# A graph network on one core: edge sums stored by rank with two carry lanes, node stages that gather two rows per index, and resident indices and coefficients

## The chip, the cores and the metric

The kernel runs on one core of one Trainium2 chip. The metric is the device time in microseconds. TensorE (PE) multiplies matrices, VectorE (DVE) and ScalarE (ACT) work on elements, GpSimd (POOL) issues the gathers, SyncE (SP) the plain loads and stores. All engines take their instructions in order and wait for one another by semaphores.

## The reference

50000 nodes with 128 features, 50000 edges sorted by destination, each edge with one of 8 types. Two relational convolutions, a layer norm, graph attention with 8 heads, a feed-forward block with two batch norms, and a last layer norm. Cut to what matters:

```python
h = x @ W_emb + b_emb
node_norm = ...            # 1 / count of the highest edge type that ends in the node
for l in range(2):
    W = einsum('rb,bdf->rdf', w_coe[l], bases[l])      # 8 types out of 4 bases
    msg = einsum('nd,rdf->rnf', h, W)[etype, src] * node_norm[dst]
    h = relu(bn(segment_sum(msg, dst) + h @ self_loop[l]))
x = layernorm(x + h)
Q, K, V = x @ Wq, x @ Wk, x @ Wv                       # 8 heads of 16
ex = exp(clip(sum(Q[dst] * K[src]) / 4, -5, 5))
out = segment_sum(V[src] * ex, dst) / segment_sum(ex, dst)
y = batch_norm(x + out @ Wo + bo)
x = layernorm(x + batch_norm(y + relu(y @ W1 + b1) @ W2 + b2))
```

All in float32.

## The kernel before

The stages run one after the other. Small ones set up: `const` loads, `arr` turns the edge lists so that a column is a tile of edges, `place`, `fold` (weights), `count` (edges per node, by one-hot matmuls in half precision over 396 tiles), `idx` (the table row at which each node's sum stands). Then `conv0`, `node0`, `conv1`, `node1`, `att`, `proj`, `ffn`, `fin`.

The **edge stages** (`conv0`, `conv1`, `att`) walk over 396 tiles of 127 edges and one carry lane, four tiles a step, 99 steps. POOL gathers each tile's source rows by an index column (`conv_src`; in `att` also the rows of q by destination), TensorE turns them and multiplies by the four bases, DVE and ACT combine the four products with each edge's coefficients into `conv_val`. The matrix `conv_same` (edges of equal destination) then sums within the tile on TensorE: DVE makes it by comparing, lane by lane, the destinations in a row against those in a column, which TensorE turns before that from `conv_out` (L789). The sum of a tile's last destination goes by ACT into the carry lane of the next tile, and each tile's 128 rows of sums go to the table `sums` (in `att`: `att`), of which a destination's last edge row holds the whole sum. In the conv stages DVE also copies index columns for the step (L700, L704, L705) and makes the coefficients from the edge types (L707 to L716).

The **node stages** (`node0`, `node1`, `proj`) walk over groups of 512 nodes, 4 per partition: 97 full groups and a tail with 84 partitions, 97.66 in all. Per group POOL makes four gathers of 128 rows of the table by `node_idx` (`gather_groups`, L986), a copy of a column of `start_i`. In `node0` DVE finds each node's normalizer from the 8 type counts beside the sums by a chain of eight operations (L1113 to L1120), TensorE multiplies the group's own rows and adds the bias of each type; the bias comes by turning a 128x8 tile per row (`node_typed`), two matmuls of 8 rows, and one bfloat16 matmul of `shift`. DVE scales and adds (L1099).

`timeline(...)` writes each engine's program as a software pipeline: parts of a step stand at different depths, four buffers (`U`), a hardware loop with peeled ends. The order on each engine is written out by hand.

## Time and profile before

| | us |
|---|---|
| median of 3 runs | 4693.46 |
| lowest and highest run | 4682.75, 4697.83 |
| profiled execution, device time by its span | 4690.0 |
| `count` and `idx` | 158.7 and 8.4 |
| `conv0`, `conv1` | 563.8, 565.4 |
| `node0`, `node1` | 695.7, 558.2 |
| `att`, `proj` | 1013.5, 506.5 |
| `ffn`, `fin` | 347.3, 212.0 |

A row of a stage gives busy time by engine. TensorE is busy 80% of the span, POOL 56%, DVE 59%, ACT 39%. A busy TensorE at a granted clock of 0.50 does half the work per microsecond of one at 1.00.

### The profile page before, as it was taken

The page shows a single profiled execution, that of the slowest core. Times are in us where ns is not written, and L with a number is a line of the kernel's source. Part 1 is how long each engine was busy: PE and PEld are TensorE (multiplying, and loading weights), DVE is VectorE, ACT ScalarE, POOL GpSimd, SP SyncE. Part 2 cuts the span into 40 slices and gives each one's busy share as a digit, 9 for nine tenths or more (in the row PEclk, how much of TensorE's full clock was granted, in tenths as well). Part 3 has the DMA queues.
Part 4 walks back from the last instruction along what each step waited for, and adds up shares of the span by engine and source line. Part 5 has one row for each costly group of instructions (what it writes and reads, how often), then busy time and mean ns, then how long its engine had stood idle before and what let it go on. Part 6 is the DMA issues. An engine that isn't in the chain of part 4 may idle for free. (4 is left out here: it accounts for less than half of the span.)

```text
span 4690.0 us, 83826 instructions
## 1 busy us (share of the span) xinstructions
PE 3728.9 (80%) x15695; PEld 2407.3 (51%) x15695; DVE 2774.6 (59%) x11833; ACT 1842.8 (39%) x5527; POOL 2618.7 (56%) x2770
## 2 busy tenths in 40 slices
PE   3499998999998999976666566666665666689999
PEld 1155555666665555555656344444443444444456
DVE  6989997444444999977665233333333444456677
ACT  0056664222222666656655222222222222234468
POOL 0076665555554666657766577777775777700000
PEclk8999998666666999989988577666666788799999
DMA  0033333444453333358999222222222567944489
GB/s 23 2 94 98 97 98 96 116 116 121 118 114 79 95 94 94 97 154 258 247 228 216 79 81 81 81 79 81 81 81 80 149 160 156 157 141 154 153 308 370
DMA packets 435147, 601.15 MB, mean 128 GB/s; under 512 B 72889, under 2 KB 228796, under 8 KB 435096
## 3 DMA queue, kind: packets, MB, share of 16 engines
q1 hardware_dynamic: 346776, 416.61, 26.4%
q0 software_dynamic: 88320, 183.99, 21.3%
q8 instruction: 16, 0.26, 0.0%
q14 instruction: 35, 0.29, 0.0%
HBM read 365.62 MB, written 234.70 MB: 128 GB/s over the span
## 5 line engine op out<-in xcount | busy, mean ns | idle before, releaser
L986 POOL DMA_INDIRECT node_ag<-sums,node_idx x784 | 749.4, 956 | 493.9 <-DVE node_z L1099 204.0
L764 PE MATMUL conv_mul_ps<-bases,conv_xT 128*128 128x512 f32 x1584 | 817.5, 598 | 4.9 <-issue 3.4
L671 POOL DMA_INDIRECT conv_xg<-in_x,conv_src x396 | 374.2, 945 | 393.1 <-DVE conv_src L700 282.0
L807 PEld LDWEIGHTS conv_sum_ps<-conv_val,conv_same 128*128 128x128 f32 x1584 | 281.9, 188 | 443.8 <-ACT conv_val L820 339.0
L693 DVE SCALAR_TENSOR_TENSOR conv_part<-conv_mul_ps,conv_coe,conv_part 128x128 f32<-128x128 f32 x1584 | 457.1, 343 | 56.7 <-ACT conv_part L742 56.0
L671 POOL DMA_INDIRECT conv_xg<-h,conv_src x396 | 373.8, 944 | 195.4 <-issue 129.0
L876 POOL DMA_INDIRECT att_qg<-q,att_dsti x396 | 373.6, 943 | 150.1 <-issue 115.2
L986 POOL DMA_INDIRECT proj_ag<-att,proj_idx x392 | 372.3, 950 | 145.9 <-issue 104.6
L900 DVE TENSOR_TENSOR att_qk<-att_qg,att_kv_ps 128x512 f32<-128x512 f32 x99 | 68.1, 687 | 635.5 <-PE att_kv_ps L957 635.5
L876 POOL DMA_INDIRECT att_xg<-x,att_src x396 | 373.7, 944 | 120.7 <-issue 101.5
L742 ACT ACTIVATE conv_part<-conv_mul_ps,conv_coe 128x128 f32<-128x128 f32 x792 | 290.8, 367 | 245.5 <-PE conv_mul_ps L764 244.6
L1006 PE MATMUL node_mul_ps<-loop,node_hT 128*128 128x128 f32 x1568 | 379.8, 365 | 0.0
L957 PE MATMUL att_kv_ps<-qkv,att_xT 128*128 128x256 f32 x792 | 358.0, 549 | 0.7 <-ACT att_xT L940 0.7
L807 PE MATMUL conv_sum_ps<-conv_val,conv_same 128*128 128x136 f32 (+1 forms) x1584 | 329.6, 290 | 3.6 <-ACT conv_val L820 2.4
L1006 PEld LDWEIGHTS node_mul_ps<-loop,node_hT 128*128 128x128 f32 x1568 | 282.2, 239 | 75.9 <-issue 48.9
L1099 DVE SCALAR_TENSOR_TENSOR node_z<-node_ag,node_top,node_mul_ps 128x128 f32<-128x128 f32 x392 | 110.0, 343 | 350.2 <-PE node_mul_ps L1006 350.2
L807 PE MATMUL att_sum_ps<-att_val,att_same 128*128 128x136 f32 x792 | 244.6, 405 | 84.1 <-ACT att_val L820 83.4
L995 PE MATMUL node_hT_ps<-ident,node_ht 128*128 128x128 f32 (+1 forms) x784 | 173.7, 363 | 145.3 <-DMA node_ht<-h 137.7
L807 PEld LDWEIGHTS att_sum_ps<-att_val,att_same 128*128 128x128 f32 x792 | 178.2, 272 | 185.8 <-ACT att_val L820 121.5
L940 ACT COPY att_xT<-att_xT_ps 128x512 f32<-128x512 f32 x99 | 58.0, 586 | 529.5 <-PE att_xT_ps L968 529.5
L1005 PE MATMUL node_mul_ps<-bias,node_typedT 8*128 8x128 f32 (+1 forms) x784 | 261.6, 426 | 0.0
L748 ACT COPY conv_xT<-conv_xT_ps 128x512 f32<-128x512 f32 x198 | 115.9, 585 | 365.5 <-PE conv_xT_ps L774 354.7
(241 smaller groups left out, 7774.7 us busy)
## 6 DMA issues: line engine op xcount, KB each, us to landing
sums<-conv_out SPq DMA_DIRECT2D x99, 272.0 KB
att<-att_out SPq DMA_DIRECT2D x99, 272.0 KB
sums<-conv_out SPq DMA_DIRECT2D x99, 256.0 KB
node_ht<-in_x SPq DMA_DIRECT2D x97, 256.0 KB
h<-node_hs SPq DMA_DIRECT2D x97, 256.0 KB, 3.0
node_ht<-h SPq DMA_DIRECT2D x97, 256.0 KB
node_xt<-in_x SPq DMA_DIRECT2D x97, 256.0 KB
x<-node_x SPq DMA_DIRECT2D x97, 256.0 KB, 5.1
```

What stands on the lines that cost most here:

```text
L671: pool.indirect_dma_start(out=xg[s.h][:, u, :], out_offset=None, in_=nodes, in_offset=bass.IndirectOffsetOnAxis(ap=src4[s.h][:, u:u + 1], ...
L693: nc.vector.scalar_tensor_tensor(into, mul_ps[u][:, b, :], coe[s.h][:, u, b:b + 1], part[:, u, b - 1, :], ALU.mult, ALU.add)\
L742: nc.scalar.activation(part[:, u, 0, :], mul_ps[u][:, 0, :], ACT.Copy, scale=coe[s.h][:, u, 0:1])\
L748: nc.scalar.copy(slot(xT, s)[:, :, :], xT_ps[:, :, :]).then_inc(xT_set, 1)
L764: nc.tensor.matmul(mul_ps[u][:, :, :].rearrange("p b d -> p (b d)"), slot(xT, s)[:, u, :], basis, start=True, stop=True).then_inc(mul, 1)
L807: nc.tensor.matmul(sum_ps[:, PLACE[u], 0:width], same[s.h][:, u, :], slot(val, s)[:, u, :], start=True, stop=True)\
L876: pool.indirect_dma_start(out=into[s.h][:, u, :], out_offset=None, in_=rows, in_offset=bass.IndirectOffsetOnAxis(ap=idx[s.h][:, u:u + 1], ...
L957: kv = nc.tensor.matmul(slot(kv_ps, s)[:, u, :], slot(xT, s)[:, u, :], c.qkv[:, D:], start=True, stop=True)
L986: pool.indirect_dma_start(out=into[s.h][0:s.p, j, :], out_offset=None, in_=table, in_offset=bass.IndirectOffsetOnAxis(ap=idx4[s.h][0:s.p, ...
L995: last = nc.tensor.transpose(ps[:, j * s.p:(j + 1) * s.p], rows[0:s.p, j, :], c.ident[0:s.p, 0:s.p])
L1005: nc.tensor.matmul(ps[0:s.p, j, :], typedT[:, j * s.p:(j + 1) * s.p], c.bias8[:, :], start=False, stop=False)
L1006: last = nc.tensor.matmul(ps[0:s.p, j, :], hT[:, j * s.p:(j + 1) * s.p], c.loop[:, layer, :], start=False, stop=j == JN - 1)
```

## The change

Tiles hold 126 edges and two carry lanes, 400 tiles in 100 steps. A tile stores its sums by rank: `rank_edges` numbers each tile's distinct destinations, and `conv_same` compares the lane number with the rank, so that no destinations are turned. The ranks leave two nodes 2i and 2i+1 in neighbouring rows of the table. `weigh_edges` computes once, for all tiles, rank, eight coefficients (two layers) and eight type flags, which lie in `edge` (17 numbers per edge); conv steps copy four tiles of it. `find_pairs` takes the place of `count` and `idx`: float one-hot matmuls give, per pair of nodes, its table row and two flags. The node stages make two gathers a group, each of 128 indices and two rows per index; where the first node of a pair has no edges, `shift_pairs` moves its row to the second by a predicated copy. `node0` takes one transpose and one matmul of 33 rows over 512 columns for the biases, and a chain of seven operations. `proj` multiplies by the flags of existing nodes. POOL's programs of all these stages are written out without a loop, and take their index columns straight from the resident lists.

```diff
+def unrolled(full, tail, body):
+
+    for k in range(full + (1 if tail else 0)):
+        body(Step(U, k // U, k % U, P if k < full else TAIL_P))
 
...
+                .then_inc(hot_set, 1)
+            dve.wait_ge(hot_set, 1)
+            n = LAYERS * BASES
+            for r in range(TYPES):
+                for l in range(LAYERS):
+                    for b in range(BASES):
+                        k = l * BASES + b
+                        into = c.edge[:, :, COE + k]
+                        w = c.coe[:, l, r * BASES + b:r * BASES + b + 1]
+                        if r == 0:
+                            nc.vector.tensor_scalar(spare[k][:, :], c.edge[:, :, KIND + r], w, None, ALU.mult).then_inc(chain, 1)
+                            continue
+                        dve.wait_ge(chain, (r - 1) * n + k + 1)
+                        of, to = (spare[k][:, :], into) if r % 2 else (into, spare[k][:, :])
+                        nc.vector.scalar_tensor_tensor(to, c.edge[:, :, KIND + r], w, of, ALU.mult, ALU.add).then_inc(chain, 1)
...
                     dve.wait_ge(binned, after(s, U))
+                    t = s.k * UT
+                    nc.vector.tensor_tensor(hot_p[s.h][:, :, :], mid(c.iota[:, 0:P], UT), bc(c.place_p[:, bass.ds(t, UT)], P),
+                                            ALU.is_equal)
                     for u in range(UT):
-                        t = s.k * UT + u
-                        nc.vector.tensor_scalar(hot_p[s.h][:, u, :], c.iota16[:, 0:P],
-                                                c.place_p[:, bass.ds(t, 1)], None, ALU.is_equal)
-                        last = nc.vector.tensor_scalar(hot_f[s.h][:, u, :], c.iota16[:, :],
-                                                       c.place_f[:, bass.ds(t, 1)], None, ALU.is_equal)
+                        col = bass.ds(t + u, 1)
+                        last = nc.vector.tensor_scalar(hot_f[s.h][:, u, :], c.iota[:, :], c.place_f[:, col], c.first[:, col],
+                                                       ALU.is_equal, ALU.mult)
                     last.then_inc(hot, 1)
...
-            def body(at):
-                if s := at(0):
-                    pool.wait_ge(x_turned, after(s, U))
-                    pool.wait_ge(src_set, after(s))
-                    pool.sem_inc(pace, 1)
-                    for u in UP:
-                        pool.indirect_dma_start(out=xg[s.h][:, u, :], out_offset=None, in_=nodes,
-                                                in_offset=bass.IndirectOffsetOnAxis(ap=src4[s.h][:, u:u + 1], axis=0))\
-                            .then_inc(gathered[s.h], 16)
-            timeline(pool, STEPS, False, 1, body)
+            def body(s):
+                pool.wait_ge(x_turned, after(s, U))
+                pool.sem_inc(pace, 1)
+                for u in UP:
+                    t = tile_columns(s) + u
+                    pool.indirect_dma_start(out=xg[s.h][:, u, :], out_offset=None, in_=nodes,
+                                            in_offset=bass.IndirectOffsetOnAxis(ap=c.src_i[:, t:t + 1], axis=0))\
+                        .then_inc(gathered[s.h], 16)
+            unrolled(STEPS, False, body)
...
-                if s := at(0):
-                    wait_indices_used(dve, gathered, s, UT)
-                    nc.vector.tensor_copy(src4[s.h][:, :], c.src_i[:, bass.ds(tile_columns(s), UT)]).then_inc(src_set, 1)
                 if s := at(1):
-                    t = bass.ds(tile_columns(s), UT)
-                    dve.wait_ge(dst_turned, after(s, U))
-                    nc.vector.tensor_copy(in4[s.h][:, :], c.in_f[:, t])
-                    nc.vector.tensor_copy(out4[s.h][:, :], c.out_f[:, t]).then_inc(dst_set, 1)
-
-                    nc.vector.tensor_tensor(hot[s.h][:, :, :], bc(c.typ_f[:, t], TYPES), mid(c.iota[:, :], UT),
-                                            ALU.is_equal).then_inc(hot_set, 1)
-                    w = c.coe[:, layer, :].rearrange("p (r b) -> p b r", b=BASES)
-                    dve.wait_ge(hot_set, after(s))
-                    for u in range(UT):
-                        last = nc.vector.tensor_tensor(prod[:, u, :, :], mid(hot[s.h][:, u, :], BASES), w, ALU.mult)
-                    last.then_inc(prod_set, 1)
-                    dve.wait_ge(scaled, after_tile(s, 0, U))
-                    dve.wait_ge(prod_set, after(s))
-                    nc.vector.tensor_reduce(coe[s.h][:, :, :], prod[:, :, :, :], X, ALU.add).then_inc(coe_set, 1)
+                    dve.wait_ge(summed, after_tile(s, 0, U))
+                    dve.sem_inc(pace_edge, 1)
+                    nc.vector.tensor_copy(edge4[s.h][:, :, :], c.edge[:, bass.ds(tile_columns(s), UT), :])\
+                        .then_inc(edge_set, 1)
                 if s := at(3):
                     dve.wait_ge(summed, after_tile(s, 0, 2))
                     if width > D:
-                        nc.vector.tensor_copy(slot(val, s)[:, :, D:], hot[s.h][:, :, :])
+                        nc.vector.tensor_copy(slot(val, s)[:, :, D:], edge4[s.h][:, :, KIND:])
                     combine(s, UP[0:2], 0)
                 if s := at(2):
-                    compare_targets(nc, dve, s, dst_ps, in4, same, summed, dst_turned, same_set)
+                    compare_ranks(nc, c, dve, s, edge4[s.h][:, :, 0], same, edge_set, same_set)
...
-def turn_targets(nc, c, pe, s, out4, dst_set, dst_ps, same_set, dst_turned):
-
...
-    for u in UP:
-        last = nc.tensor.transpose(dst_ps[:, u, :], out4[s.h][:, u:u + 1].to_broadcast([P, P]), c.ident[:, :])
-    last.then_inc(dst_turned, 1)
...
+def compare_ranks(nc, c, dve, s, rank4, same, rank_set, same_set):
+
+    dve.wait_ge(rank_set, after(s))
+    nc.vector.tensor_tensor(same[s.h][:, :, :], mid(c.iota[:, 0:P], UT), bc(rank4, P), ALU.is_equal).then_inc(same_set, 1)
 
...
-def gather_groups(pool, table, into, idx4, idx_set, used, gathered, pace):
-
-    def body(at):
-        if s := at(0):
-            pool.wait_ge(used, after(s, U))
-            pool.wait_ge(idx_set, after(s))
-            pool.sem_inc(pace, 1)
-            for j in range(JN):
-                pool.indirect_dma_start(out=into[s.h][0:s.p, j, :], out_offset=None, in_=table,
-                                        in_offset=bass.IndirectOffsetOnAxis(ap=idx4[s.h][0:s.p, j:j + 1], axis=0))\
-                    .then_inc(gathered[s.h], 16)
-    timeline(pool, FULL, True, 1, body)
+def gather_groups(pool, c, table, into, used, gathered, pace):
+
+    def body(s):
+        pool.wait_ge(used, after(s, U))
+        pool.sem_inc(pace, 1)
+        for a in range(JN // 2):
+            pair = into[s.h][0:s.p, 2 * a:2 * a + 2, :].rearrange("p j d -> p (j d)")
+            idx = c.pair_i[0:s.p, s.k * 2 + a:s.k * 2 + a + 1]
+            pool.indirect_dma_start(out=pair, out_offset=None, in_=table,
+                                    in_offset=bass.IndirectOffsetOnAxis(ap=idx, axis=0)).then_inc(gathered[s.h], 16)
+    unrolled(FULL, True, body)
+
+
+GATHERS = JN // 2
+
+
+def shift_pairs(nc, c, dve, s, ag, skip2, width, gathered, shifted):
+
+
+    dve.wait_ge(gathered[s.h], landed(s, GATHERS))
+    nc.vector.tensor_copy(skip2[:, :], c.skip[:, bass.ds(s.k * 2, 2)]).then_inc(shifted, 1)
+    dve.wait_ge(shifted, 3 * s.k + (1 + 3 * s.u))
+    dve.sem_inc(shifted, 1)
+    rows = ag[s.h][0:s.p, :, :].rearrange("p (a b) d -> p a b d", b=2)
+    nc.vector.copy_predicated(rows[:, :, 1, :], bc(skip2[0:s.p, :], width), rows[:, :, 0, :])\
+        .then_inc(shifted, 1)
+    dve.wait_ge(shifted, 3 * s.k + (3 + 3 * s.u))
 
 
 def turn(nc, c, ps, rows, s):
...
-def multiply_rows(nc, c, layer, ps, hT, s, typedT=None):
-
-
-    nc.tensor.matmul(ps[0:s.p, :, :], c.ones16[:, 0:s.p], c.shift16[:, layer, :, :], start=True, stop=False)
+def multiply_rows(nc, c, layer, ps, hT, s):
+
+
     for j in range(JN):
-        if typedT is not None:
-            nc.tensor.matmul(ps[0:s.p, j, :], typedT[:, j * s.p:(j + 1) * s.p], c.bias8[:, :], start=False, stop=False)
         last = nc.tensor.matmul(ps[0:s.p, j, :], hT[:, j * s.p:(j + 1) * s.p], c.loop[:, layer, :], start=False,
...
@@ -1053,11 +1106,14 @@
                     pe.wait_ge(copied, after(s))
                     pe.wait_ge(typed_copied, after(s))
                     pe.wait_ge(scaled, after(s, 4))
-                    multiply_rows(nc, c, 0, mul_ps[s.h], slot(hT, s), s, slot(typedT, s)).then_inc(mul, 1)
+                    nc.tensor.matmul(mul_ps[s.h][0:s.p, :, :], slot(typedT, s)[0:KINDS, 0:s.p], c.bias[:, :, :],
+                                     start=True, stop=False)
+                    multiply_rows(nc, c, 0, mul_ps[s.h], slot(hT, s), s).then_inc(mul, 1)
                 if s := at(2):
...
-                    turn(nc, c, slot(typedT_ps, s), typed[s.h], s).then_inc(typed_turned, 1)
+                    nc.tensor.transpose(slot(typedT_ps, s)[:, 0:s.p], typed[s.h][0:s.p, :], c.ident[0:s.p, 0:s.p])\
+                        .then_inc(typed_turned, 1)
...
+                    chain(nc.vector.scalar_tensor_tensor(key[0:p, :, :], counts, 0.0, keys, ALU.is_gt, ALU.mult))
+                    chain(nc.vector.tensor_tensor(key[0:p, :, :], key[0:p, :, :], counts, ALU.add))
+                    chain(nc.vector.tensor_reduce(top_i[0:p, :], key[0:p, :, :], X, ALU.max))
+                    chain(nc.vector.tensor_scalar(low_i[0:p, :], top_i[0:p, :], KEY - 1, None, ALU.bitwise_and))
+                    chain(nc.vector.tensor_scalar(top[0:p, :], low_i[0:p, :], 1.0, None, ALU.max))
                     chain(nc.vector.reciprocal(top[0:p, :], top[0:p, :]))
-                    nc.vector.tensor_copy(c.norm[0:p, bass.ds(s.k * JN, JN)], top[0:p, :])
+                    chain(nc.vector.tensor_tensor(norm[s.h][0:p, :], top[0:p, :], some, ALU.mult))
```

POOL in conv0, node0 and conv1 (`conv_xg` the gathered rows of nodes, `node_ag` the gathered sums, `sums` the table). Before, two of the loop's steps in node0:

```order
L983 REGISTER_ALU
L986 DMA node_ag<-sums,node_idx 128x136 x4
L982 REGISTER_ALU
L983 REGISTER_ALU
L986 DMA node_ag<-sums,node_idx 128x136 x4
```

After, the whole of three stages:

```order
L744 DMA conv_xg<-in_x,src_i 128x128 x400
L736 UNCONDITIONAL_BRANCH
L111 ISA
L1082 UNCONDITIONAL_BRANCH
L1025 DMA node_ag<-sums,pair_i 128x272 x194
L1025 DMA node_ag<-sums,pair_i 84x272 x2
L1081 UNCONDITIONAL_BRANCH
L111 ISA
L737 UNCONDITIONAL_BRANCH
L744 DMA conv_xg<-h,src_i 128x128 x400
```

The four gathers of a group have become two of twice the width, and all gathers of a stage stand in one line without a loop.

VectorE in conv0's loop, from the end of one step's combining on (`conv_hot`, `conv_prod`, `conv_coe` are type flags, products and coefficients). Before:

```order
L700 COPY conv_src<-src_i 128x4
L704 REGISTER_ALU
L704 COPY conv_in<-in_f 128x4
L705 REGISTER_ALU
L705 COPY conv_out<-out_f 128x4
L707 REGISTER_ALU
L707 TENSOR_TENSOR conv_hot<-typ_f,iota 128x32
L710 REGISTER_ALU
L712 TENSOR_TENSOR conv_prod<-conv_hot,coe 128x32 x4
L714 REGISTER_ALU
L716 TENSOR_REDUCE conv_coe<-conv_prod 128x16
```

After:

```order
L774 COPY conv_edge<-edge 128x68
L777 ISA
L779 COPY conv_val<-conv_edge 128x4x8
L761 REGISTER_ALU
L766 SCALAR_TENSOR_TENSOR conv_part<-conv_mul_ps,conv_edge,conv_part 128x128
```

Nine instructions on data have become one copy of 68 numbers; the copy of the flags and the combining follow as before.

TensorE in node0's loop, one step (`node_mul_ps` the sums of rows and biases, `node_hT` the turned rows). Before:

```order
L1002 MATMUL node_mul_ps<-shift,ones 128x512
L1005 MATMUL node_mul_ps<-bias,node_typedT 128x128
L1006 MATMUL node_mul_ps<-loop,node_hT 128x128
L1005 MATMUL node_mul_ps<-bias,node_typedT 128x128
L1006 MATMUL node_mul_ps<-loop,node_hT 128x128
L1005 MATMUL node_mul_ps<-bias,node_typedT 128x128
L1006 MATMUL node_mul_ps<-loop,node_hT 128x128
L1005 MATMUL node_mul_ps<-bias,node_typedT 128x128
L1006 MATMUL node_mul_ps<-loop,node_hT 128x128
L1059 REGISTER_ALU
L995 MATMUL node_typedT_ps<-ident,node_typed 8x128 x4
```

After:

```order
L1109 MATMUL node_mul_ps<-bias,node_typedT 128x512
L1057 MATMUL node_mul_ps<-loop,node_hT 128x128 x4
L1115 MATMUL node_typedT_ps<-ident,node_typed 128x128
L1049 MATMUL node_hT_ps<-ident,node_ht 128x128 x4
L1109 MATMUL node_mul_ps<-bias,node_typedT 128x512
```

One matmul of 512 columns stands ahead of the four rows' own, and the flags are turned in one piece instead of four.

## Rows read from the trace of the kernel before

**Rows 1.** Windows, one per stage; their columns stand in the first line.

```profile
core 0: us, PE busy (x) PEld busy (x) DVE busy (x) ACT busy (x) POOL busy (x), PEclk, DMA share, GB/s
...
227.60:791.40 563.80, 550.25 (x2376) 323.52 (x2376) 508.96 (x2278) 342.26 (x1286) 374.21 (x396) 0.98 0.36 95
791.40:1487.10 695.70, 675.28 (x2450) 450.01 (x2450) 285.29 (x1470) 165.07 (x294) 369.64 (x392) 0.61 0.46 113
...
2052.50:2610.70 558.20, 360.06 (x2450) 326.60 (x2450) 354.68 (x1666) 329.57 (x784) 379.77 (x392) 0.89 0.90 230
2610.70:3624.20 1013.50, 651.28 (x2376) 440.47 (x2376) 352.81 (x1288) 231.32 (x990) 747.35 (x792) 0.68 0.29 79
3624.20:4130.70 506.50, 313.80 (x1372) 221.74 (x1372) 213.23 (x784) 115.07 (x197) 372.33 (x392) 0.81 0.71 155
```

**Rows 2.** Timeline of TensorE, the transposes of one conv0 step; start, duration, idle before.

```profile
505.52 0.60 PE L789 MATMUL conv_dst_ps<-ident,conv_out 128*128 128x128 f32 x4
505.96 0.60 PE L774 MATMUL conv_xT_ps<-ident,conv_xg 128*128 128x128 f32 x4
```

**Rows 3.** Timeline of POOL in att, inside the loop.

```profile
3000.08 0.94 POOL L876 DMA_INDIRECT att_xg<-x,att_src  x1 [0.30 <-issue]
3001.33 0.94 POOL L876 DMA_INDIRECT att_qg<-q,att_dsti  x1 [0.30 <-issue]
```

**Rows 4.** Timeline of POOL in proj, outside the loop: a gather of the tail, 84 rows.

```profile
4116.36 0.93 POOL L986 DMA_INDIRECT proj_ag<-att,proj_idx  x1 [0.30 <-issue]
```

**Rows 5.** Waits in node0: engine, line, waited for; total, times, longest us.

```profile
DVE node_z L1099 <- PE node_mul_ps L1006: 350.2, 98, 5.9
```

**Rows 6.** Timeline of TensorE in node0, a slow step.

```profile
1101.28 0.79 PE L1005 MATMUL node_mul_ps<-bias,node_typedT 8*128 8x128 f32 x2
...
1106.93 1.06 PE L995 MATMUL node_typedT_ps<-ident,node_typed 128*8 128x128 f32 x4
...
1108.90 0.60 PE L1002 MATMUL node_mul_ps<-shift,ones 128*128 128x512 bf16 x1
```

**Rows 7.** Windows in node0, two that follow each other.

```profile
836.70:840.10 3.40, 3.40 (x19) 2.49 (x20) 0.65 (x5) 0.38 (x1) 2.48 (x4) 1.00 0.65 195
840.10:850.30 10.20, 10.15 (x35) 6.51 (x32) 5.09 (x25) 2.88 (x6) 4.89 (x6) 0.50 0.37 92
```

**Rows 8.** Waits in proj.

```profile
DVE proj_den L1330 <- DMA proj_ag<-att,proj_idx: 277.4, 98, 7.0
```

**Rows 9.** Timeline of VectorE in the stage arr: copies of 396 elements.

```profile
31.96 0.56 DVE L290 COPY dst_f<-arr_pt 128x396 f32<-128x396 f32 x1
32.44 0.56 DVE L291 COPY typ_f<-arr_pt 128x396 f32<-128x396 f32 x1
```

**Rows 10.** Timeline of VectorE in node0, one step.

```profile
1107.18 1.12 DVE L1099 SCALAR_TENSOR_TENSOR node_z<-node_ag,node_top,node_mul_ps 128x128 f32<-128x128 f32 x4 [4.59 <-PE node_mul_ps L1006]
1108.22 0.17 DVE L1113 TENSOR_SCALAR node_rank<-node_ag 128x32 f32<-128x32 f32 x1
...
1110.12 0.18 DVE L1123 TENSOR_TENSOR node_typed<-node_ag,node_top 128x32 f32<-128x32 f32 x1
```

**Rows 11.** Timelines of TensorE at half clock, in node1 and in proj.

```profile
2070.11 1.92 PE L1006 MATMUL node_mul_ps<-loop,node_hT 128*128 128x128 f32 x8
2071.90 0.83 PE L995 MATMUL node_x1T_ps<-ident,node_x 128*128 128x128 f32 x4
...
3820.45 1.92 PE L1357 MATMUL proj_mul_ps<-proj_oT,wo 128*128 128x512 f32 x2
3822.16 1.06 PE L1361 MATMUL proj_mul_ps<-ident,proj_xb 128*128 128x128 f32 x4
```

**Rows 12.** Timeline of VectorE in node1, one step.

```profile
2300.31 1.12 DVE L1243 SCALAR_TENSOR_TENSOR node_z<-node_ag,node_norm,node_mul_ps 128x128 f32<-128x128 f32 x4 [0.80 <-DMA node_ag<-sums,node_idx]
...
2304.02 0.20 DVE L1236 COPY node_idx<-start_i 128x4 int32 x1
```

**Rows 13.** Lines by form in att: count, busy, mean ns, idle before.

```profile
L876 POOL DMA_INDIRECT att_xg<-x,att_src x396 | 373.7, 944 | 120.7 <-issue 101.5 <-DVE att_dsti L891 18.9 <-DVE att_qk L900 0.3
```

481 lines of the change are left out of this document (265 added, 216 removed).

## The prediction

> **What bounds the kernel now.** I read the stages first, by windows cut where one stage ends, and then asked of each large stage which engine the others wait for. The profiled execution spans 4690.0 us; the median of the runs is 3.5 us above it, so the sum below is made against 4690.0 and 3.5 is added at the end. In the table the reader is to compare busy time with the stage: conv0 is TensorE (550 of 564 us), conv1 the same instructions again; node0 is TensorE too (675 of 696), but at a mean granted clock of 0.61; in node1 and proj no engine is near full; att has POOL at 747 of 1014 [rows 1].
>
> Inside a conv step TensorE goes from matmul to matmul, and between two steps stand two sets of four transposes, of the targets and of the gathered rows; a set takes 505.96 − 505.52 = 0.44 us [rows 2]. POOL's gathers start 1.248 us apart (0.94 busy, 0.30 idle) however long the loop waits elsewhere [rows 3]. That is a floor of 4.99 us for four gathers (a conv step, a node group) and of 9.98 for eight (an att step: 99 × 9.98 = 988 of 1014 us). The tail's gathers, which stand outside the loop and have 84 rows, take the same 0.93 us [rows 4].
>
> In node0 VectorE waits 350 us for TensorE [rows 5]. One of its slow steps has 5.65 us of bias and loop matmuls and 1.97 us for eight transposes [rows 6]; the clock there alternates between 3.4 us at 1.00 and 10.2 at 0.50 [rows 7], so part of the cost is the clock itself. proj waits 277 us for its gathers [rows 8].
>
> **Setup stages.** Counting goes at VectorE's pace, 158.7/396 = 0.40 us per tile by the stage's time. find_pairs has per step one 128x512 comparison (about 0.6 by the 0.48 us of a 396-element copy) and four two-operation comparisons of 196 elements; these have no row in float, and lie between 0.23 (half the copy's length, [rows 9]) and the old 0.40. VectorE's steps are then 1.55 to 2.2 us, and TensorE's four float matmuls of 196 columns fit beside them (4 × 196/512 × 0.86 = 1.31, with 0.86 as half of the 1.71 below); I take 1.55, 100 steps and 5 us of closing chain: 160 against count's and idx's 167, −7 (bounds −30, TensorE alone, and +58). weigh_edges is new: 64 chained instructions over 400 elements, at the copy's 0.48 or, strided, a little more: 64 × 0.485 = 31, and a one-hot over 3200 elements, 3.9 by the same rate: +35 (34 to 40). rank_edges replaces place_edges with about twenty instructions of 400 to 504 elements, twelve transposes and a matmul: 20 × 0.48 + 3 × 0.44 + 0.9 and some waits, less place's 3.7: +10. Eight further loads and one transposed table less: about +2. Sum **+40**.
>
> **conv.** Each step loses one set of transposes, 0.44 us, on the engine that sets the pace; 99 × 0.44 = 43.6, and a hundredth step costs 5.1: 563.8 − 43.6 + 5.1 = 525, both stages **−77**. The VectorE work that goes (three index copies, the one-hot, four products and a reduction) was beside TensorE and gives nothing; the 128x68 copy that comes is hidden likewise, VectorE being busy 509 of 564 us before and less after. If the step falls to 5.09, POOL's 4.99 is next: 100 × 4.99 + 16 = 515 is the lower bound. The upper one is 535 a stage, if only half of the transposes' time is recovered.
>
> **att.** POOL has no slack, and 100 steps gather 800 times instead of 792: 8 × 1.248 = **+10**.
>
> **node stages in common.** Two gathers a group take POOL 2.50 us instead of 4.99, if a gather of two table rows per index costs POOL what one of one row does. No row shows a wider one: bounds are 1.248 and, by bytes, 0.30 + 2 × 0.945 = 2.19 us. The nearest rows speak for the first, since fewer rows took no less [rows 4] and the instruction has 128 indices either way. The bytes stay: half the gathers of twice the length, beside loads and stores that leave DMA at 0.46 in node0 and 0.71 in proj; only node1's 0.90 is near a limit, and there a delay is in the upper bound. SP's issues don't change. VectorE pays: a copy of two flags (0.2) with a wait, and copy_predicated over 2x136 or 2x128, which no row shows. Behind its wait for the gather stand, in the same queue, the rest of this group's links and the next group's scalings, for which TensorE's four accumulators and ScalarE wait. It writes 256 elements or 272: lower bound 0.31 (by the rate of the copy in [rows 9]), upper 0.85 (three inputs read at less than half that rate); taken 0.42, the rate of the copy and a fixed part, since it is nearest to a copy.
>
> **node0.** VectorE's own step now: four scalings 1108.22 − 1107.18 = 1.04, then nine links in 1.90, 0.21 each [rows 10]. After: 1.04 + 0.22 + 0.42 + 1.90 = 3.57. TensorE loses six of eight K=8 bias matmuls, the bf16 shift matmul and three of the eight transposes. The rest at half clock, each from such a stretch: eight loop matmuls without bias between them 1.79, one float matmul of 512 columns 1.71 [rows 11], five transposes 5/8 × 1.97 = 1.23: 4.73, and about half of it at full clock. So VectorE bounds the step at full clock (3.57), TensorE at half (4.73). How much of the time each holds I choose between neighbours: node1, whose TensorE is idle a third of the time, has a mean of 0.89; att has 0.68 [rows 1]. Taken 0.80, full for 0.6 of the time: 1/(0.6/3.57 + 0.4/4.73) = 3.96 us a group; with 97.66 groups and five steps of filling (in each stage an estimate, by how far its engines stand apart in the pipeline), 387 + 19 = 406: **−290**. Bounds: 3.57 throughout, 368; the clock at 0.61 as now (full for 0.22 of the time, 4.41 a group), 450; half clock throughout, 481.
>
> **node1.** VectorE's own step is 2304.22 − 2300.31 = 3.91 [rows 12]; beside it POOL's 4.99 and loads that keep DMA at 0.90 made 5.41 on average. An index copy goes (0.11), flags, wait and predicated copy come (0.75): 4.6; with some of the waiting for loads kept, 4.8. 97.66 × 4.8 + 30 for the fill = 499: **−59**. Bounds 468 (VectorE at 0.31 for the copy and no waits) and 540 (loads still late).
>
> **proj.** VectorE is busy 213.2/97.66 = 2.18 a group [rows 1]; the flags, the predicated copy, one more product with a wait come, an index copy goes: 3.15. TensorE at half clock 1.71 + 1.79 + 0.88 = 4.4. With the clock at 0.9 (0.81 now, and less waiting in between): 1/(0.8/3.15 + 0.2/4.4) = 3.33, times 97.66 and 13 for the fill: 338, **−168**. Bounds 310 (VectorE throughout, the predicated copy at 0.31) and 409 (clock at 0.61, 4.05 a group).
>
> Sum: 40 − 77 − 290 + 10 − 59 − 168 = −544: 4146, and with the 3.5, **4150**.
>
> A rule that speaks against the change: VectorE's copies could lock POOL out. Here att's gathers took 944 ns on average, as in the single rows, with four copies of four elements beside each step [rows 13], so such copies cost POOL nothing. The 128x68 copy that conv gets has no row; were it and the one-hot copy to stop POOL for their length, 0.2 and 0.17 by the links of [rows 10], conv's step would be 4.99 + 0.37 = 5.36 instead of 5.09. The Trainium skill, page "SBUF — State Buffer", section "Who interferes with whom", says that a VectorE copy in a two-port mode holds a port pair shared with GpSimd exclusively for the whole instruction, so that GpSimd cannot write descriptors. By that rule conv would stand at the 5.36, and att at 0.17 a step more; the trace shows nothing of it for 4-element copies.
>
> **The rivals.**
> *PE stays slow.* The clock stays at node0's 0.61 because the shorter step is still packed: node0 450 and proj 409: +44 and +71, 4265. For it: att's 0.68 with idle time between. Chance 0.15.
> *VectorE all the way.* Full clock in node0 and proj, predicated copy at its lower bound: node0 357, proj 310, node1 488: −88, 4062. For it: conv's 0.98 at full load. 0.17.
> *Wide gathers cost by bytes.* 2 × 2.19 = 4.39 a group: node0 448, proj 442: 4296. Against it, [rows 4]. 0.07.
> *Predicated copy at 0.85.* 0.4 a group in three stages, the half-clock stretches hiding a little: +110, 4260. 0.07.
> *Port lock.* conv at 5.36 a step, 27 a stage, att 17 in all: about 4220. 0.05.
> *Slower than before: POOL's unrolled gathers stall.* The loop goes and 2188 gathers stand in a straight line. If the next instruction comes late by x us each, conv and att have no slack: 1600 x must exceed 544, x = 0.34 us. Against it: gathers that stand outside loops have the same 0.94 and 0.30 [rows 4]; but these stretches are short, and only a long one could run dry. 0.04.
> The forecast itself, 4100 to 4200, has 0.45.
>
> **How the numbers follow.** 0.45 + 0.17 + 0.15 + 0.07 + 0.07 + 0.05 + 0.04 = 1. The predicted time is the likeliest case's. The range must reach the neighbours on both sides: 4030 (full clock, and conv nearer to its lower bound) to 4310 (bytes on POOL); outside are the stall and the combinations of dear cases. Changes within 0.3% (14 us) can't be told from none by a measurement of this kernel. Faster 0.95, all cases but the stall and a remainder; within 0.3%, 0.01; slower 0.04.
>
> **What would show it right or wrong.** conv0's TensorE: no conv_dst rows, step 5.1, stage near 525. node0: POOL rows of 0.94 at 1.25, two a group; VectorE's waits for TensorE gone in part and the mean clock near 0.80; stage near 406. node1 near 499 with VectorE's wait for the gather gone; proj near 338; att 1024. copy_predicated's mean: 0.42. A gather mean of 1.9, idle on POOL beyond 0.30 in att, a clock of 0.6 in node0, or a predicated copy over 0.7 would each make the forecast wrong by the rival's sum.

## The result and the profile after

The changed kernel takes 4266.4 us (median of 4 runs, 4259.0 to 4276.3); the kernel before takes 4688.5 on the same chip (4 runs, 4682.8 to 4697.8). The ratio is 0.9104, with a 95% interval of 0.9083 to 0.9125: faster, by 422 us where 544 were forecast, and inside the range of 4030 to 4310, though not in the 4100 to 4200 that the forecast held likeliest. The profiled execution spans 4271.3 us.

The windows of the changed kernel, one per stage (`weigh_edges`, `find_pairs`, conv0, node0, conv1, node1, att, proj), with the columns of [rows 1]:

```profile
core 0: us, PE busy (x) PEld busy (x) DVE busy (x) ACT busy (x) POOL busy (x), PEclk, DMA share, GB/s
...
61.40:116.60 55.20, 0.45 (x1) 0.18 (x1) 53.90 (x65) 0.00 (x0) 0.00 (x0) 1.00 0.00 0
...
128.30:311.70 183.40, 161.98 (x804) 133.23 (x804) 179.80 (x511) 0.00 (x0) 0.00 (x0) 1.00 0.00 0
311.70:839.50 527.80, 512.75 (x2000) 282.63 (x2000) 414.85 (x1500) 346.68 (x1299) 386.81 (x400) 0.98 0.37 103
839.50:1299.40 459.90, 391.95 (x1470) 245.57 (x1470) 332.28 (x1478) 135.26 (x294) 185.68 (x196) 0.72 0.58 171
1299.40:1822.70 523.30, 507.68 (x2000) 279.17 (x2000) 410.86 (x1401) 340.82 (x1299) 382.38 (x400) 0.98 0.37 100
1822.70:2332.10 509.40, 329.30 (x2403) 292.75 (x2450) 409.75 (x1765) 321.22 (x784) 185.71 (x196) 0.97 0.78 252
2332.10:3357.60 1025.50, 609.80 (x2000) 417.36 (x2000) 337.03 (x1000) 234.01 (x1000) 759.04 (x800) 0.68 0.28 78
3357.60:3710.60 353.00, 238.20 (x1372) 172.69 (x1372) 293.92 (x981) 115.36 (x197) 186.28 (x196) 0.97 0.76 222
```

Against [rows 1] and the forecast, in us:

| stage | before | forecast | after | off by |
|---|---|---|---|---|
| all of setup | 227.6 | 268 | 311.7 | +44 |
| conv0 and conv1 | 1129 | 1052 | 1051 | −1 |
| node0 | 695.7 | 406 | 459.9 | +54 |
| node1 | 558.2 | 499 | 509.4 | +10 |
| att | 1013.5 | 1024 | 1025.5 | +2 |
| proj | 506.5 | 338 | 353.0 | +15 |
| `ffn` and `fin` | 559.3 | 559 | 560.7 | +2 |

The last column adds up to 126 and not to 116, as the profiled execution is 5 us longer than the median and the forecast's last 3.5 us belong to no stage.

POOL's gathers by form: count, busy time, mean ns of one, idle before. A gather of two rows per index (L1025) occupies POOL as long as one with one row (944 in [rows 13], 0.94 in [rows 3]).

```profile
L744 POOL DMA_INDIRECT conv_xg<-in_x,src_i x400 | 386.8, 967 | 430.6 <-PEq L119 308.9 <-issue 93.0 <-PE conv_xT_ps L832 28.7
L922 POOL DMA_INDIRECT att_xg<-x,src_i x400 | 380.2, 950 | 122.0 <-issue 122.0
L1025 POOL DMA_INDIRECT node_ag<-sums,pair_i x392 | 371.4, 947 | 585.3 <-DVE node_z L1297 256.1 <-DVE node_z L1155 224.0 <-issue 66.7
```

Waits in node0: VectorE's 350 us for TensorE [rows 5] are 50, and POOL now waits for VectorE.

```profile
POOL node_ag L1025 <- DVE node_z L1155: 224.0, 93, 6.7
DVE node_z L1155 <- PE node_mul_ps L1057: 50.1, 39, 3.6
```

One step of node0 at the full clock, a timeline of VectorE and POOL (start, duration). It answers to [rows 10]:

```profile
1006.04 1.12 DVE L1155 SCALAR_TENSOR_TENSOR node_z<-node_ag,node_norm,node_mul_ps 128x128 f32<-128x128 f32 x4
1007.08 0.16 DVE L1037 COPY node_skip<-skip 128x2 int32 x1
1007.39 0.47 DVE L1041 COPY_PREDICATED node_ag<-node_skip,node_ag 128x272 f32<-128x272 int32 x1 [0.15 <-DVEq L1039]
1007.89 0.19 DVE L1170 SCALAR_TENSOR_TENSOR node_key<-node_ag,keys 128x32 f32<-128x32 f32 x1
1007.97 0.95 POOL L1025 DMA_INDIRECT node_ag<-sums,pair_i  x1 [1.76 <-DVE node_z L1155]
...
1008.57 0.34 DVE L1173 TENSOR_SCALAR node_low_i<-node_top_i 128x4 int32<-128x4 int32 x1
1008.94 0.17 DVE L1174 TENSOR_SCALAR node_top<-node_low_i 128x4 f32<-128x4 int32 x1
...
1009.22 0.95 POOL L1025 DMA_INDIRECT node_ag<-sums,pair_i  x1 [0.30 <-issue]
...
1009.79 0.38 DVE L1177 COPY norm<-node_norm 128x4 f32 x1
1009.86 0.30 DVE L1179 TENSOR_TENSOR node_typed<-node_ag,node_norm 128x32 f32<-128x32 f32 x1
1010.00 1.12 DVE L1155 SCALAR_TENSOR_TENSOR node_z<-node_ag,node_norm,node_mul_ps 128x128 f32<-128x128 f32 x4
```

Two things are to be seen. The step is 1010.00 − 1006.04 = 3.96 us, the next scalings starting at 1010.00. And the TENSOR_SCALAR of four elements that starts 0.60 us into a gather takes 0.34 and ends with it (1008.91 against 1008.92), where the same kind right behind it takes 0.17; the COPY that starts 0.57 into the next gather takes 0.38 and ends with that one, at 1010.17.

Each fourth step is longer. VectorE's program is a hardware loop of four steps, whose branch (L71) it passes 23 times in the stage (durations in ns); there VectorE stands idle 0.26 us for nothing but its own instructions, and the step at the full clock takes 4.39 us.

```profile
L71 DVEq COMPARE_BRANCH  x23: 50/56/74, 873.0 to 1272.9; - x23
...
1032.98 0.30 DVE L1179 TENSOR_TENSOR node_typed<-node_ag,node_norm 128x32 f32<-128x32 f32 x1
1033.55 1.12 DVE L1155 SCALAR_TENSOR_TENSOR node_z<-node_ag,node_norm,node_mul_ps 128x128 f32<-128x128 f32 x4 [0.26 <-issue]
```

At half clock, TensorE in the same stage. The step is 1016.51 − 1011.44 = 5.07 us; the bias pair takes 2.00 of it, start to start:

```profile
1011.44 2.07 PE L1109 MATMUL node_mul_ps<-bias,node_typedT 33*128 33x512 f32 x2
1013.44 2.07 PE L1057 MATMUL node_mul_ps<-loop,node_hT 128*128 128x128 f32 x8
1015.30 0.42 PE L1115 MATMUL node_typedT_ps<-ident,node_typed 128*128 128x128 f32 x1
1015.52 1.06 PE L1049 MATMUL node_hT_ps<-ident,node_ht 128*128 128x128 f32 x4
1016.51 1.42 PE L1109 MATMUL node_mul_ps<-bias,node_typedT 33*128 33x512 f32 x2
```

VectorE by form in the setup stages. In weigh_edges and find_pairs the instructions cost more than the forecast's 0.48 and 0.23 to 0.40 from the rows of before:

```profile
L678 DVE TENSOR_SCALAR find_hot_f<-iota,place_f,first 128x196 f32<-128x196 f32 x400 | 125.3, 377 | 0.0
L674 DVE TENSOR_TENSOR find_hot_p<-iota,place_p 128x512 f32<-128x512 f32 x100 | 68.5, 685 | 0.1
L588 DVE SCALAR_TENSOR_TENSOR edge<-edge,coe,coe_spare 128x400 f32<-128x400 f32 x32 | 26.8, 911 | 0.0
```

### The profile page after: what moved, and what is told of

Read it like the earlier page. It is cut to its first block and busy times, and to the rows that moved or that the text cites. A ratio compares the mean times of both kernels' runs of the same rounds, so it can differ in the third digit from the quotient of the medians.

```text
span 4271.3 us, 76046 instructions
## 1 busy us (share of the span) xinstructions
PE 3299.5 (77%) x13926; PEld 2118.5 (50%) x13997; DVE 2831.6 (66%) x10068; ACT 1814.8 (42%) x5563; POOL 2088.3 (49%) x2203
## 5 line engine op out<-in xcount | busy, mean ns | idle before, releaser
L1025 POOL DMA_INDIRECT node_ag<-sums,pair_i x392 | 371.4, 947 | 585.3 <-DVE node_z L1297 256.1
L766 DVE SCALAR_TENSOR_TENSOR conv_part<-conv_mul_ps,conv_edge,conv_part 128x128 f32<-128x128 f32 x1600 | 481.6, 345 | 194.8 <-ACT conv_part L801 193.3
L744 POOL DMA_INDIRECT conv_xg<-in_x,src_i x400 | 386.8, 967 | 430.6 <-PEq L119 308.9
L922 POOL DMA_INDIRECT att_qg<-q,dst_i x400 | 378.9, 947 | 155.6 <-issue 121.7
L744 POOL DMA_INDIRECT conv_xg<-h,src_i x400 | 382.4, 956 | 138.7 <-issue 115.0
L922 POOL DMA_INDIRECT att_xg<-x,src_i x400 | 380.2, 950 | 122.0 <-issue 122.0
L801 ACT ACTIVATE conv_part<-conv_mul_ps,conv_edge 128x128 f32<-128x128 f32 x800 | 294.2, 368 | 241.0 <-PE conv_mul_ps L823 240.6
L1025 POOL DMA_INDIRECT proj_ag<-att,pair_i x196 | 186.3, 950 | 172.7 <-DVE proj_o L1390 114.7
L1057 PE MATMUL node_mul_ps<-loop,node_hT 128*128 128x128 f32 x1568 | 257.4, 316 | 2.6 <-issue 0.2
L823 PEld LDWEIGHTS conv_mul_ps<-bases,conv_xT 128*128 128x128 f32 x1600 | 244.9, 192 | 13.0 <-issue 4.7
```

What stands on the lines that cost most here:

```text
L744: pool.indirect_dma_start(out=xg[s.h][:, u, :], out_offset=None, in_=nodes, in_offset=bass.IndirectOffsetOnAxis(ap=c.src_i[:, t:t + 1], ax ...
L766: nc.vector.scalar_tensor_tensor(into, mul_ps[u][:, b, :], edge4[s.h][:, u, at_coe + b:at_coe + b + 1], part[:, u, b - 1, :], ALU.mult, AL ...
L801: nc.scalar.activation(part[:, u, 0, :], mul_ps[u][:, 0, :], ACT.Copy, scale=edge4[s.h][:, u, at_coe:at_coe + 1])\
L823: nc.tensor.matmul(mul_ps[u][:, :, :].rearrange("p b d -> p (b d)"), slot(xT, s)[:, u, :], basis, start=True, stop=True).then_inc(mul, 1)
L922: pool.indirect_dma_start(out=into[s.h][:, u, :], out_offset=None, in_=rows, in_offset=bass.IndirectOffsetOnAxis(ap=idx[:, t:t + 1], axis=0))\
L1025: pool.indirect_dma_start(out=pair, out_offset=None, in_=table, in_offset=bass.IndirectOffsetOnAxis(ap=idx, axis=0)).then_inc(gathered[s.h ...
```

## The experiments

Each is the changed kernel with one edit. They are single runs, unless an interval is given; the kernel before took 4700.8 us beside the first four and 4692.8 beside the next four. The changed kernel's own four runs lie 17 us apart, so a single run that differs by less shows nothing by its time alone. Stage times are from the trace; `...` marks lines left out of a diff.

**The comparison's numbers in PSUM.** conv_same compares lane numbers with ranks, two inputs in SBUF.

```diff
+            nc.vector.tensor_copy(iota_ps[:, :], c.iota[:, 0:P]).then_inc(iota_set, 1)
...
-    nc.vector.tensor_tensor(same[s.h][:, :, :], mid(c.iota[:, 0:P], UT), bc(rank4, P), ALU.is_equal)
+    nc.vector.tensor_tensor(same[s.h][:, :, :], mid(iota_ps[:, :], UT), bc(rank4, P), ALU.is_equal)
```

> The lane numbers that conv_same is compared with lie in PSUM instead of SBUF; nothing else changes. Theory 1: a VectorE compare with both inputs in SBUF holds back a gather that is issued while it runs. In the changed kernel 49 of conv0's 400 gathers and 22 of conv1's take over 1.0 us, and all of them (after the stages' first) start some 0.4 us after a conv_same compare; with one input in PSUM these are gone, the mean gather falls from 967 and 956 to 945 ns, conv0 from 527.8 to about 517, conv1 from 523.3 to 518, the whole by some 14 us. Theory 2: the long gathers come from POOL's program being written out without a loop; then the same number stays long and no stage moves by more than 2 us. The Trainium skill, page SBUF - State Buffer, section Who interferes with whom, says that a VectorE instruction with two SBUF inputs contends with a GpSimd instruction that reads SBUF; by that rule theory 1 holds.

Measured: 4265.4. conv0's gathers fall from a mean of 967 to 944 ns (below), so the comparison had held them. The stages don't follow: conv0 527.1 and conv1 521.9, as TensorE's step of 5.05 us bounds them. att, which POOL bounds, takes 1020.9 after 1025.5; but in the run with TensorE's idle time filled, without this edit, it takes 1021.5, so a gain there is not shown.

```profile
L745 POOL DMA_INDIRECT conv_xg<-in_x,src_i x400 | 377.6, 944 | 429.4 <-PEq L119 307.8 <-issue 113.1 <-PE conv_xT_ps L835 8.5
```

**The edge record field by field**, so that weigh_edges reads and writes 400 neighbouring numbers.

```diff
-keep("edge", [P, TILES, FIELDS])
+keep("edge", [P, FIELDS, TILES])
...
```

> The table edge is laid out field by field, so that weigh_edges reads and writes neighbouring numbers instead of every 17th; the conv steps' copy of 68 numbers reads strided instead. Theory 1: the 0.84 us between the starts of weigh_edges' chained instructions (0.485 was taken) is the price of the stride; dense they start 0.48 to 0.5 apart, and the stage falls from 55.2 to 33 to 36 us; conv unchanged within 3 us. Theory 2: it is the instruction itself, three operands in SBUF and a chained wait; the stage stays at 52 to 55.

Measured: 4253.3; weigh_edges 54.6 to 37.6 (both cut 0.6 us narrower than the window above), conv unchanged (527.5, 523.1). The mean of one instruction:

```profile
L588 DVE SCALAR_TENSOR_TENSOR edge<-edge,coe,coe_spare 128x400 f32<-128x400 f32 x32 | 17.8, 630 | 0.0
```

The stride cost 0.28 us an instruction, and without it the stage is 3 us above the forecast's 35.

**Without the predicated copy.** Left out: no pair's row is moved.

```diff
-    nc.vector.copy_predicated(rows[:, :, 1, :], bc(skip2[0:s.p, :], width), rows[:, :, 0, :])\
-        .then_inc(shifted, 1)
...
```

> The predicated copy is left out in the three node stages (the flags are still copied and waited for), so that pairs whose first node has no edges are not moved. Theory 1: VectorE's own step bounds proj and node1 and node0's steps at full clock. It becomes 0.5 us shorter: proj 353 to about 305, node1 509 to 460, node0 by the two-level sum 1/(0.44/3.46 + 0.56/5.08) = 4.21 a group, 460 to about 430; in all some 125 us less. Theory 2: node1 is held by its loads and node0 by TensorE: then only proj falls, by 48, and the others by under 10.

Measured: 4099.1; node0 394, node1 469, proj 289. node0 and proj give more than the copy's own time: with the copy gone, the short instructions behind it stand elsewhere in a gather, and proj's denominators take 181 ns in the median instead of 417. node0's mean clock is 0.83, with a full-clock step of 3.39 us:

```profile
837.40:1231.50 394.10, 343.36 (x1470) 211.57 (x1470) 268.82 (x1381) 135.17 (x294) 185.14 (x196) 0.83 0.68 199
```

**Without the bias matmul.** Left out: node0's biases by type.

```diff
-                    nc.tensor.matmul(mul_ps[s.h][0:s.p, :, :], slot(typedT, s)[0:KINDS, 0:s.p], c.bias[:, :, :],
-                                     start=True, stop=False)
...
```

> node0's bias matmul of 33 rows and 512 columns is left out (the flags are still turned). Theory 1: at half clock TensorE sets the step, 5.08 us of which the bias takes 2.0; without it TensorE's step is 3.1 at half clock, below VectorE's 3.96 at any clock, and node0 falls from 460 to some 400 (97.66 x 3.96 and the fill). Theory 2: VectorE sets the pace throughout and the uneven steps come from something else: node0 stays within 10 us of 460.

Measured: 4219.5; node0 409.9 at a clock of 0.73, the others as they were.

```profile
838.00:1247.90 409.90, 247.50 (x1274) 203.80 (x1274) 327.53 (x1478) 135.13 (x294) 185.15 (x196) 0.73 0.65 191
```

Of 97 steps (start to start of the scalings) 68 take 3.9 to 4.1 us and none over 4.5, where the changed kernel has 36 over 4.9; 22 take 4.4, each a fourth one, across the loop's turn. The longest steps were thus TensorE's at half clock.

**The masked TENSOR_SCALAR as SCALAR_TENSOR_TENSOR**, in proj (denominators) and node0 (low bits).

```diff
-nc.vector.tensor_scalar(den[0:p, :, :], ag[s.h][0:p, :, D:], 1e-30, None, ALU.max)
+nc.vector.scalar_tensor_tensor(den[0:p, :, :], ag[s.h][0:p, :, D:], 1e-30, ag[s.h][0:p, :, D:], ALU.max, ALU.max)
...
```

> Two instructions of one SBUF input and a scalar (TENSOR_SCALAR) are written as SCALAR_TENSOR_TENSOR with the same input twice, with the same result: proj's floor of the denominators (128x32) and node0's masking of the key (128x4). Theory 1: in the changed kernel a COPY or TENSOR_SCALAR on VectorE that begins 0.5 to 0.7 us after a gather's start ends with that gather (0.53 + 0.42, 0.60 + 0.34: 0.94 to 0.95), so POOL holds it back; the other form isn't held. Then the floor falls from 393 to some 190 ns and proj from 353 by 20 to about 333; the masking from 333 to 190 ns, node0 by 0.15 us in its full-clock steps, 460 to about 452. Theory 2: they are slow because they follow the predicated copy or read its data: then both stay within 20 ns of what they were and so do the stages. By the Trainium skill, page SBUF - State Buffer, section Who interferes with whom, GpSimd and a VectorE copy or tensor_scalar in a two-port mode lock each other out for whole instructions: theory 1.

Measured: 4240.4; denominators 395 to 193 ns, low bits 335 to 162; proj 353 to 334.9, node0 459.9 to 445.3. In node0 the copy of the normaliser comes to start earlier in its gather and takes 170 ns in the median too; with neither held, the full-clock step is 3.77 us instead of 3.96. The denominators in the changed kernel and here (least, median and longest in ns):

```profile
L1382 DVE TENSOR_SCALAR proj_den<-proj_ag x98: 178/417/428, 3365.4 to 3701.2; 128x32 f32<-128x32 f32 x97, 84x32 f32<-84x32 f32 x1
...
L1383 DVE SCALAR_TENSOR_TENSOR proj_den<-proj_ag x98: 186/193/194, 3350.9 to 3668.9; 128x32 f32<-128x32 f32 x97, 84x32 f32<-84x32 f32 x1
```

**The short copies on ScalarE**: flags in all three node stages, normalisers in node0 and node1.

```diff
+    act.wait_ge(shifted, 2 * s.k + 2 * (1 - U + s.u))
+    nc.scalar.copy(skip2[s.h][:, :], c.skip[:, bass.ds(s.k * 2, 2)]).then_inc(skip_set, 1)
...
-    nc.vector.tensor_copy(skip2[:, :], c.skip[:, bass.ds(s.k * 2, 2)]).then_inc(shifted, 1)
-    dve.wait_ge(shifted, 3 * s.k + (1 + 3 * s.u))
+    dve.wait_ge(skip_set, after(s))
...
```

> The small copies of the node stages go from VectorE to ScalarE, a step ahead: the two flags of a group (all three stages, with VectorE's wait for its own copy), node0's copy of the normalizer and node1's. Theory 1: VectorE's own step sets the pace of node1 and proj, and of node0 at full clock. It loses 0.3 to 0.4 us in node0 (3.96 to 3.6: 460 to about 438), 0.65 in node1 (4.93 to 4.3: 509 to about 449), 0.3 in proj (353 to about 324): some 110 less in all. Theory 2: node1 is held by its loads or by ScalarE, which gets more to do; then node1 moves by under 20, and the whole by under 70.

Measured: 4078.2, the largest step of all. node1 509.4 to 461.4 and proj 353 to 305.3 are near the expectation's size; node0 falls by 98 to 362.4, far more than expected. Its window (the columns are those above) goes with that: VectorE's step is 3.3 to 3.4 us now (3.73 across the loop's turn), and the clock has gone from 0.72 to 0.95.

```profile
838.20:1200.60 362.40, 303.91 (x1470) 183.66 (x1470) 290.07 (x1283) 153.29 (x490) 186.69 (x196) 0.95 0.74 217
```

**Later gathers in node0**, waiting for the typed counts of two groups before.

```diff
-        pool.wait_ge(used, after(s, U))
+        pool.wait_ge(used, after(s, back))
...
-            gather_groups(pool, c, table, ag, scaled, gathered, pace)
+            gather_groups(pool, c, table, ag, typed_set, gathered, pace, 2)
```

> node0's gathers wait for VectorE's typed product of two groups before instead of the scaling of four groups before: the same work, the gathers start some 2 us later in VectorE's step. Theory 1 (POOL's gather holds back copies and tensor_scalars that begin in its second half): the masking L1173 (333 ns) and the copy L1177 (357 ns) fall to about 170 to 220 ns, VectorE's step from 3.96 to about 3.75 and node0 from 460 to some 445, unless other copies come to lie under the gathers. Theory 2 (they are slow for what they read): both stay over 320 ns, node0 within 5 us.

Measured: 4271.4. The low bits take 183 ns and the normaliser's copy 170 (from 335 and 369), so the hold follows where the gather lies. But node0 is 457.8: the clock is 0.75, and 33 of 97 steps still take over 4.9 us. Freeing these two instructions did not move the stage here; in the run with the masked operations rewritten, which frees both as well, it took 445.3. Both are single runs.

**find_pairs with the first-flag folded into the other one-hot** (400 instructions of 128 with two operations and 400 of 196 with one).

```diff
+                        nc.vector.tensor_scalar(hot_p[s.h][:, u, :], c.iota[:, 0:P], c.place_p[:, col], c.first[:, col],
+                                                ALU.is_equal, ALU.mult)
...
```

> find_pairs: the row number is multiplied into the 128-wide comparison (four TENSOR_SCALAR with two operations) and the 196-wide one has one operation; the 128x512 comparison goes. Theory 1: the two-operation form over 196 elements is the dear part (0.29 us from start to start); with one operation 196 elements take about 0.19 and 128 with two 0.21: a step of 1.6 instead of 1.77, the stage 183 to about 168. Theory 2: the form doesn't matter, each instruction has its 0.1 us and a cycle per element: 4 x (0.29 + 0.22) = 2.04, the stage rises to about 210.

Measured: 4288.4; find_pairs 183.4 to 201.7. With two operations 128 elements take 335 ns where 196 take 377, and 196 take 310 with one: most of an instruction's price here does not go with its elements.

**TensorE's idle time filled.** node0's group is transposed twice; nothing is left out.

```diff
+                    turn(nc, c, slot(hT_ps, s), ht[s.h], s)
                     turn(nc, c, slot(hT_ps, s), ht[s.h], s).then_inc(turned, 1)
```

> The changed kernel; in the first node stage TensorE transposes each group of h_in twice, into the same place, before it is handed on: four more transposes of 128 columns in a step (0.65 us at the full clock, 1.06 at half, by the rows of the four that are there), in the 0.82 us that TensorE stands idle in a step of 3.96 us at the full clock. Theory 1 (the clock falls because TensorE stands idle in each step, and more work in the gap keeps it up): the stage's mean clock rises from 0.72 to 0.9 or more, most steps take 3.96 to 4.1 us, and the stage takes 390 to 410 us instead of 460, though it does more; the kernel about 4210. Theory 2 (the clock falls whether TensorE is idle or not; the added work is only more work): the share of steps at half clock stays, and those take 5.08 + 1.06 = 6.1 us; the stage takes 490 to 520 us and the kernel about 4310.

Measured: 4236.7 (4233.9 to 4241.6; ratio to the kernel before 0.9030, 0.9012 to 0.9048). The stage does more work and takes 424.2 instead of 459.9, as its clock is 0.93:

```profile
838.50:1262.70 424.20, 351.81 (x1862) 237.60 (x1862) 329.20 (x1479) 135.07 (x294) 185.41 (x196) 0.93 0.63 185
```

60 of 97 steps take 3.9 to 4.1 us, 4 over 4.9. The 424 is above the 390 to 410 of theory 1, since 23 steps take 4.3 to 4.5; 15 of the changed kernel's do too. All but one in either are fourth steps, those across the turn of VectorE's loop, which theory 1 left out: 22 times 0.42 is 9 us.

**Three together** (short copies on ScalarE, edge record by field, numbers in PSUM), and **four** (with the masked operations as well); the diffs are those above.

> The changed kernel with three edits together: flags and normalisers copied by ScalarE, the edge record stored field by field, the comparison's numbers in PSUM. Theory 1 (the three act in different stages, each on what bounds it): 4078 - 17 (weigh_edges 54.6 to 37.6) - 5 (attention, bound by GpSimd's gathers: 1024.7 to about 1020) = 4056 us, with the first node stage at about 362 and its clock near 0.95, conv unchanged at 527 and 523. Theory 2 (the first node stage's 362 hung on where the copies happened to fall in a gather, and falls back when the stages ahead move): the stage returns towards 410 to 460 with a clock of 0.72 to 0.83, and the time is 4100 to 4155.

> As the run beside it, and the two masked TENSOR_SCALAR (the projection's denominator and the first node stage's low bits) as SCALAR_TENSOR_TENSOR. Theory 1 (with the copies on ScalarE nothing of VectorE is held by a gather any more: 186 and 173 ns against 192 and 162 for the other form): the same as the run beside it within 5 us, about 4056. Theory 2 (some of them are still held, now that the stages have moved): 10 to 25 us below the run beside it, all in the projection and the first node stage.

Measured, both over three rounds: 4052.5 (4052.3 to 4071.5; ratio to before 0.8648, 0.8620 to 0.8676) and 4052.6 (4048.3 to 4080.3; ratio 0.8636, 0.8618 to 0.8655). Theory 1 of both holds: 4056 was forecast, and the fourth edit adds nothing measurable. The stages of the first are 37.6, 360.7 (node0), 462.8, 1021.4 and 304.8. The profiled execution of the second is 28 us longer, of which 27 lie in node0: the mean clock there is 0.84 where the first has 0.95, at the same full-clock step, with two windows of 24 us at half clock throughout. Here are one at the full clock, the first of those two, and the whole stage:

```profile
868.00:892.00 24.00, 21.02 (x105) 12.63 (x106) 20.18 (x91) 11.00 (x36) 13.28 (x14) 1.00 0.79 232
...
916.00:940.00 24.00, 24.00 (x75) 15.78 (x74) 13.43 (x60) 6.74 (x22) 9.01 (x10) 0.50 0.55 165
...
820.30:1207.30 387.00, 337.91 (x1470) 206.87 (x1470) 287.68 (x1282) 153.58 (x490) 186.44 (x196) 0.84 0.68 203
```

## Why the prediction was right, and where its 116 us went

**Right, by its own steps.** The number is inside the range, but outside the 4100 to 4200 of the forecast itself, and it lies at the sums of two rivals (4265, 4260) whose stages did not come: nearly every term was mis-sized to the same side, and the range was wide enough. The steps held better than the sizes. Conv lost one set of transposes: stages of 527.8 and 523.3 against 525, the removed VectorE work hidden, as the stages came out within 3 us. A gather of two rows costs POOL what one of one row does (947 ns, 1.25 apart), so "wide gathers cost by bytes" falls, and POOL left the node stages' path. att paid for 800 gathers, 12 us for the 10 forecast. The unrolled gathers don't stall. The predicated copy was nearly sized right in itself: 0.46, 0.45 and 0.49 for the 0.42 taken. node0's form, VectorE at the full clock and TensorE at half, is what the steps of 3.96 and 5.07 and the run without biases show.

**Mis-sized: setup, +44.** The step "64 chained instructions over 400 elements, at the copy's 0.48" measured 0.79 apiece (0.84 for the 56 with three operands), mostly by stride: the edge record's other layout gave 17 of the 20 us back. "I take 1.55" for find_pairs' step measured 1.77: that was the lower end of the forecast's own range, with 0.23 us for each two-operation comparison, which takes 0.29 start to start (0.61 + 4 × 0.29). That is 23 us; the two make up all of the 44 but 1.

**Mis-sized: node0, +54.** Three terms. VectorE's 3.57 (its terms add up to 3.58) is 3.96: 0.17 for flags and predicated copy (0.81 from the flags on, 0.64 taken), 0.21 for the held instructions, of which the run that freed them gave back 0.19. TensorE's 4.73 is 5.07, as the bias matmul of 33 rows took 2.00 and not the 1.71 of one with 128, and the loops 1.86 for 1.79. And the clock, taken at 0.80, is 0.72: full for 0.44 of the time. With the measured steps, 1/(0.44/3.96 + 0.56/5.07) = 4.51 us, and the trace's mean from step to step is 4.53. So close a fit is partly luck: the sum leaves out the turn of VectorE's loop (14 full-clock steps of 4.39, some 6 us), and the steps over 4.9 reach 5.68. With the clock's share alone corrected the sum would have been 1/(0.44/3.57 + 0.56/4.73) × 97.66 + 19 = 423; so about 17 of the 54 are the clock, 37 the steps.

But the two hang together, which the forecast did not see: it drew the clock from neighbouring stages. In the changed kernel TensorE stands idle 0.82 us in a step at the full clock. With four transposes more the clock is 0.93; with VectorE's step cut to 3.3 to 3.4 us it is 0.95; with the biases gone, and so more idle time, 0.73. That more of TensorE's work in the same step holds the clock up is shown by the filled run. A short step alone does not make sure of it: without the predicated copy the step is 3.39 and the clock 0.83, and the four edits together, at the step of the three, had 0.84 in the execution that was profiled. Nor does idle time alone tell it: in the kernel before, TensorE is busy 675 of node0's 696 us at 0.61 [rows 1]. What it is in the work that counts was not told apart.

**proj: two errors that partly cancel.** Its clock was 0.97 and not the 0.9 taken, worth 338 − (3.15 × 97.66 + 13) = 17 us; VectorE's step was 3.46 in the mean and not 3.15, which costs 30. So the +15 is smaller than the step's error.

**The step that failed inside a right forecast: "such copies cost POOL nothing".** Its rows bear it out for copies of four elements, and it was the wrong question. I asked whether VectorE's copies hold POOL and not whether POOL's gathers hold VectorE's copies. In the changed kernel they do: over it and four of its variants (no predicated copy, copies on ScalarE, later gathers, three together), of 1511 TENSOR_SCALAR of the node stages, proj and att that start less than 0.5 us into a gather none takes over 0.25 us, and of 314 that start 0.5 to 0.6 into one 97% do, with 0.415 in the median, and they end with the gather. The seven other variants, taken together, show the same. The changed program locks its steps to its gathers, so the same instruction is caught nearly each time: low bits and normaliser in node0, flags in node1 (324 ns), denominators in proj (395). In proj this is shown: it gained 18 by another form of the one instruction, more than its +15. In node1 it is argued: 0.16 us a group would be 16 us, and no run took the flags' hold away by itself. SCALAR_TENSOR_TENSOR, products and reductions keep their length there; `node_typed` (L1179) takes 0.30 instead of 0.18 only right behind the held copy, and 0.185 in the run with later gathers, where the copy passes.

The Trainium skill, page "SBUF — State Buffer", section "Who interferes with whom", has both directions: copies and TENSOR_SCALAR in a two-port mode contend with GpSimd, and whoever issues first takes the pair while the other waits. The rows agree on who waits, but not that the gather holds it for its whole length: starts in its first 0.5 us pass. The same section says that an instruction with two SBUF inputs contends with a GpSimd read; here the comparison of 512 elements held conv's gathers, by a mean of 23 ns, until one input lay in PSUM.

**The rivals.** The port lock came in the reversed form and cost node stages, not conv. "PE stays slow" came in part: 0.72 between its 0.61 and my 0.80 in node0, but 0.97 in proj. "VectorE all the way" is what the copies on ScalarE then made of node0 (362 against its 357).

## What to carry to other kernels

A short copy or masked operation on VectorE beside GpSimd's gathers should be priced with the chance that it lands in a gather's end; where steps lock to gathers it lands there nearly every time, and ScalarE or another form of instruction avoids it. A stage in which TensorE waits a little in each step can run at a lower clock and pay twice; some 0.6 us off VectorE's step (3.96 to 3.3 or 3.4) was worth 98/98 = 1.0 us a step here. Read a step's length from several steps, not one: a hardware loop of four steps hid 0.42 us in each fourth. Price a strided operand and a matmul of few rows by a row of their own kind, not by the nearest dense one.

## What the runs showed of the hardware that was not expected

- TensorE doing more finished sooner: 392 transposes more in node0 and 36 us less, at a clock of 0.93 instead of 0.72.
- An indirect gather holds VectorE's COPY and TENSOR_SCALAR only where they start in its last part (0.5 us or more into 0.95).
- A gather of 1088 bytes per index occupies POOL as long as one of 512: 947 against 944 ns.
- SCALAR_TENSOR_TENSOR of 400 elements takes 911 ns with a stride of 17 numbers and 630 without.
